# A graph network and expert layer on one core: score differences in PSUM, two-slot PSUM rings, and sums and lookups put in another order

## What was changed

- The four sums of an edge group are added one at a time between VectorE's other instructions (`add_sum`), and TensorE waits for two of them at a time.
- `apart` moves from SBUF to PSUM banks 4 and 5. The fourth difference of each group is made by ScalarE (`differences`, four activations) into banks 6 and 7. The sign of the source score is turned around, so that the difference is an addition. To free the four banks, both rings of the experts have two slots (banks 0 to 1 and 2 to 3).
- GpSimd fills half of `best` before its first gate-row fetch.
- The three constants of the interleaving change; the fetching back of expert results also waits for the last minimum.
- In the chunks, TensorE transposes one chunk further ahead, between the adding and the lookup, and the tile numbers loaded for a chunk's lookup are kept for its adding.

Left out of the diff: the names of two new semaphores, and the places where the turned sign enters (three instructions of the same size, and one small instruction more ahead of the gate table's store).

```diff
@@ -211,7 +211,6 @@
 mask = sb("mask", [128, RING, G, NP], bf16)
-apart = sb("apart", [128, 2, HG, NP])
@@ -249,6 +248,7 @@
 bank16 = lambda i: PS[:, i, :].bitcast(bf16)
+apart, apart_a = (PS[:, b:b + 2, 0:HG * NP].rearrange("p r (h n) -> p r h n", h=HG) for b in (4, 6))
 gate_sums = PS[:, 0:4, :].rearrange("p b n -> p (b n)")[:, 0:NT * SLOT].rearrange("p (t d) -> p t d", t=NT)
@@ -303,7 +303,7 @@
-FETCHED, MADE, FIRST = 5.02, 4.05, 14.0
+FETCHED, MADE, FIRST = 5.4, 4.1, 16.0
 due = lambda g: FIRST + FETCHED * (g + 1)
@@ -377,6 +377,7 @@
     sp.wait_ge(MS["out"], UNITS)
+    sp.wait_ge(GS["own"], T2)
     for t in range(BACK):
@@ -406,6 +407,8 @@
     meet(pool, 5)
+    pool.wait_ge(s_x_tab, NCH * LANDED)
+    nc.gpsimd.memset(best[:, NT // 2:, :, :], BIG).then_inc(GS["half"], 1)
     pool.wait_ge(GS["tab"], LANDED)
@@ -540,7 +543,7 @@
         for f in range(FC):
-            last = nc.scalar.activation(hid[:, m % RING, f, :], bank(m % RING)[:, f * NP:(f + 1) * NP], ACT.Gelu, bias=b1c[:, ex * FC + f:ex * FC + f + 1])
+            last = nc.scalar.activation(hid[:, m % RING, f, :], bank(m % 2)[:, f * NP:(f + 1) * NP], ACT.Gelu, bias=b1c[:, ex * FC + f:ex * FC + f + 1])
         last.then_inc(MS["gelu"], 1)
@@ -551,13 +554,28 @@
+    def differences(g):
...
+        c = g * G + G - 1
+        act.wait_ge(GS["mask"], g + 1)
+        act.wait_ge(s_rows[g % RING], (g // RING + 1) * 16 * G)
+        if g >= 2:
+            act.wait_ge(GS["own"], (g - 1) * G)
+        for h in range(HG):
+            last = nc.scalar.activation(apart_a[:, g % 2, h, :], mask[:, g % RING, G - 1, :], ACT.Identity, bias=GAT[:, c, NF + h:NF + h + 1])
+        last.then_inc(GS["differ"], 1)
...
         gelu(m)
-    for g in groups_before(UNITS, 1, FETCHED * 2):
-        masks(g)
+        for g in groups_before(m, 2, 0):
+            differences(g)
+    for g in groups_before(UNITS, 2, 0):
+        if g in groups_before(UNITS, 1, FETCHED * 2):
+            masks(g)
+        differences(g)
@@ -695,8 +713,9 @@
         pe.wait_ge(e["vals"], g + 1)
-        pe.wait_ge(e["sum"], (g + 1) * G)
         for j in range(G):
+            if j % 2 == 0:
+                pe.wait_ge(e["sum"], g * G + j + 2)
@@ -752,20 +771,20 @@
-        pe.wait_ge(MS["gelu"], m + 1)
+        pe.wait_ge(MS["gelu"], m + 3)
         for f in range(FC):
...
             for a in range(2):
-                last = nc.tensor.matmul(bank(ex)[:, f * NP:(f + 1) * NP], w1_sb[:, a, q * 128:(q + 1) * 128], yT[:, a, ds(t * NP, NP)],
+                last = nc.tensor.matmul(bank(ex % 2)[:, f * NP:(f + 1) * NP], w1_sb[:, a, q * 128:(q + 1) * 128], yT[:, a, ds(t * NP, NP)],
                                         start=(a == 0), stop=(a == 1))
...
-        pe.wait_ge(MS["evac"], m + 1)
+        pe.wait_ge(MS["evac"], m + 3)
         pe.wait_ge(MS["gelu"], m + 1 + RING)
         for f in range(FC):
-            last = nc.tensor.matmul(bank(RING + ex)[0:NP, 0:DM], hid[:, ex, f, :], w2_sb[:, ex * FC + f, :], start=(f == 0), stop=(f == FC - 1))
+            last = nc.tensor.matmul(bank(2 + ex % 2)[0:NP, 0:DM], hid[:, ex, f, :], w2_sb[:, ex * FC + f, :], start=(f == 0), stop=(f == FC - 1))
         last.then_inc(MS["out"], 1)
@@ -829,13 +848,18 @@
     pe.wait_ge(GS["adm"], 1)
-    for c in range(2):
-        look_up(c, tiles_of(c))
+    at = {0: tiles_of(0)}
+    look_up(0, at[0])
+    transposed_S2(2)
+    at[1] = tiles_of(1)
+    look_up(1, at[1])
     for c in range(NC):
+        if c + 3 < NC:
+            transposed_S2(c + 3)
         if c + 2 < NC:
-            transposed_S2(c + 2)
-            look_up(c + 2, tiles_of(c + 2))
-        add_messages(c, tiles_of(c))
+            at[c + 2] = tiles_of(c + 2)
+            look_up(c + 2, at[c + 2])
+        add_messages(c, at.pop(c))
@@ -1102,15 +1126,17 @@
-        def add_sums(g):
-            _, at = nc.values_load_multi_w_load_instructions(
+        def tiles_at(g):
+            return nc.values_load_multi_w_load_instructions(
                 tmap[0][0:1, ds(g * G, G)], engines=[v.engine], min_val=0, max_val=NT - 1,
-                skip_runtime_bounds_check_because="it counts up to 24 comparisons")
-            for j in range(G):
-                sums = flat(AGG[:, ds(at[j], 1), :])
+                skip_runtime_bounds_check_because="it counts up to 24 comparisons")[1]
...
+        def add_sum(g, at, j):
+            sums = flat(AGG[:, ds(at[j], 1), :])
+            if j % 2 == 0:
                 dve.wait_ge(e["agg"], g * GP + j // 2 + 1 + 2 * GP)
-                dve.wait_ge(e["sum"], g * G + j + G)
-                v.tensor_tensor(sums, bank(4 + j // 2)[0:NP, j % 2 * DV:(j % 2 + 1) * DV], sums, ALU.add).then_inc(e["sum"], 1)
+            dve.wait_ge(e["sum"], g * G + j + G)
+            v.tensor_tensor(sums, bank(4 + j // 2)[0:NP, j % 2 * DV:(j % 2 + 1) * DV], sums, ALU.add).then_inc(e["sum"], 1)
         build_S(0, 0)
@@ -1132,6 +1158,8 @@
+                if r > 0:
+                    at = tiles_at(g - 1)
                 dve.wait_ge(e["q"], g + 1)
@@ -1139,26 +1167,34 @@
                 some_tiles()
+                if r > 0:
+                    add_sum(g - 1, at, 0)
                 o.wait()
...
+                if r > 0:
+                    add_sum(g - 1, at, 1)
...
                 if r > 0:
-                    add_sums(g - 1)
+                    add_sum(g - 1, at, 2)
...
+                if r > 0:
+                    add_sum(g - 1, at, 3)
...
                 assert o.n == PER
-            add_sums(it * R1 + R1 - 1)
+            at = tiles_at(it * R1 + R1 - 1)
+            for j in range(G):
+                add_sum(it * R1 + R1 - 1, at, j)
         if l == 0:
@@ -1177,13 +1213,16 @@
     own.did(v.tensor_reduce(a_dst, by_head(t16b[:, :, :]), AX.X, ALU.add))
-    v.tensor_reduce(a_src, by_head(t16[:, :, :]), AX.X, ALU.add).then_inc(GS["diff"], 1)
+    own.did(v.tensor_reduce(t4[:, :, :], by_head(t16[:, :, :]), AX.X, ALU.add))
+    own.wait()
+    v.tensor_scalar(less_src, t4[:, :, :], -1.0, None, ALU.mult).then_inc(GS["diff"], 1)
     v.tensor_scalar(far[:, :], loc[1][:, 0:T2], -FAR, None, ALU.mult).then_inc(GS["far"], 1)
...
     dve.wait_ge(s_x_tab, NCH * LANDED)
-    own.did(v.memset(best[:, :, :, :], BIG))
-    own.wait()
+    own.did(v.memset(best[:, 0:NT // 2, :, :], BIG))
+    own.wait()
+    dve.wait_ge(GS["half"], 1)
@@ -1191,7 +1230,7 @@
         dve.wait_ge(MS["out"], m + 1)
-        v.tensor_tensor(ob[:, t % 2, ex, :], bank(RING + ex)[0:NP, 0:DM], b2_sb[:, ex, :], ALU.add).then_inc(MS["evac"], 1)
+        v.tensor_tensor(ob[:, t % 2, ex, :], bank(2 + ex % 2)[0:NP, 0:DM], b2_sb[:, ex, :], ALU.add).then_inc(MS["evac"], 1)
@@ -1202,17 +1241,20 @@
             n = g * G + j
-            if j < G:
+            if j < G - 1:
                 if n >= 2:
                     dve.wait_ge(GS["own"], n - 1)
-                v.tensor_tensor(apart[:, n % 2, :, :], mask[:, g % RING, j, :][:, None, :].broadcast_to([128, HG, NP]),
-                                GAT[:, n, NF:DG][:, :, None].broadcast_to([128, HG, NP]), ALU.subtract).then_inc(GS["apart"], 1)
+                v.tensor_tensor(apart[:, j % 2, :, :], mask[:, g % RING, j, :][:, None, :].broadcast_to([128, HG, NP]),
+                                GAT[:, n, NF:DG][:, :, None].broadcast_to([128, HG, NP]), ALU.add).then_inc(GS["apart"], 1)
             if j > 0:
                 m = best[:, ds(at[j - 1], 1), :, :].rearrange("p a h n -> p (a h) n")
-                dve.wait_ge(GS["apart"], n)
+                if j < G:
+                    dve.wait_ge(GS["apart"], g * (G - 1) + j)
+                else:
+                    dve.wait_ge(GS["differ"], g + 1)
                 if n >= 2:
                     dve.wait_ge(GS["own"], n - 1)
-                v.tensor_tensor(m, apart[:, (n - 1) % 2, :, :], m, ALU.min).then_inc(GS["own"], 1)
+                v.tensor_tensor(m, apart[:, (j - 1) % 2, :, :] if j < G else apart_a[:, g % 2, :, :], m, ALU.min).then_inc(GS["own"], 1)
@@ -1309,9 +1351,10 @@
     exponents(o, 0)
+    gate_S(2)
     for c in range(NC):
-        if c + 2 < NC:
-            gate_S(c + 2)
+        if c + 3 < NC:
+            gate_S(c + 3)
         dve.wait_ge(GS["exp"], c + 1)
```

More of the change, by code:

```diff
@@ L272, in graph_block_kernel @@
         s_kv = [[sem(f"s_kv{i}_{r}") for r in range(RB1)] for i in range(2)]
-        GS = {k: sem(f"s_g{k}") for k in ("mask", "own", "tr", "red", "adm", "S", "tr2", "ST", "look", "e", "exp", "msg", "agg", "own2", "tab", "far", "apart", "diff", "self", "var", "std", "s", "sexp")}
+        GS = {k: sem(f"s_g{k}") for k in ("mask", "own", "tr", "red", "adm", "S", "tr2", "ST", "look", "e", "exp", "msg", "agg", "own2", "tab", "far", "apart", "differ", "half", "diff", "self", "var", "std", "s", "sexp")}
         s_rows = [sem(f"s_rows{r}") for r in range(RING)]
@@ L1171, in _ @@
             h_ = hn[:, :, 0:NF]
-            a_src, a_dst, top = hn[:, :, NF:DG], adm[:, :, 0, :], adm[:, :, 1, :]
```

(9 more changed lines are left out.)

## The program it belongs to

```python
# twice (q1.. and q2..), on embeds = layernorm(x) @ W_P_w + W_P_b + W_pos
q, k, v = embeds[rows] @ qT, embeds[cols] @ kT, embeds[cols] @ vT      # 8 heads of 16
att = exp(clip(sum(q * k, per head), -10, 10))
agg = segment_sum(att * v, rows) / (segment_sum(att, rows) + 1e-8)
embeds = layernorm(agg + embeds)
x = x + embeds @ inv_w + inv_b
# gate and experts, on y = layernorm(x)
h = y @ W_gat                                                          # 4 heads x 4 experts
a_src, a_dst = (h * att_src).sum(-1), (h * att_dst).sum(-1)
e = leaky_relu(a_src[src] + a_dst[dst])                                # with self loops
ee = exp(e - segment_max(e, dst)[dst])
agg = segment_sum(h[src] * ee, dst) / (segment_sum(ee, dst) + 1e-16)
scores = layernorm(agg + b_gat).mean(heads);  top 2 of 4 -> softmax weights g
out = x + sum_e g_e * (gelu(y @ W1[e] + b1[e]) @ W2[e] + b2[e])
```

## The kernel as it stood

| what | before |
|---|---|
| median time | 2324.26 us |
| profiled execution, its span | 2321.94 us, 2320.1 us |
| busy: PE, PEld, DVE, ACT, POOL | 68%, 56%, 80%, 34%, 48% |
| POOL fetching key and value rows, L403 | x832, 976 ns each |
| POOL fetching gate rows, L417 | x280, 1056 ns each, each followed by 0.30 us |
| DVE difference L1208, minimum L1215 | x280 each, 676 ns and 674 ns; 15.1 us idle ahead of L1215 |
| DVE filling `best`, L1185 | x1, 10.47 us from 1654.82 us on |
| PE in the dense end of the expert stage, from 2058.75 to 2088.8 us | 1.78 us (L759) and 1.73 us (L768) a unit |
| last gate-row fetch starts | 2034.85 us |

### One profiled run, no edit

One profiled execution on the slowest core, in us unless ns is written; L12 is line 12 of the kernel. 1 busy time (PEld: TensorE's weight loads), 2 busy tenths in 40 slices (PEclk: granted clock), 3 DMA queues, 4 the chain that ended last, 5 costly groups with the idle time before them and its releaser, 6 DMA issues. The chain is left out here.

```text
span 2320.1 us, 37489 instructions
## 1 busy us (share of the span) xinstructions
PE 1572.1 (68%) x9434; PEld 1301.0 (56%) x9435; DVE 1852.3 (80%) x4340; ACT 779.0 (34%) x2118; POOL 1108.9 (48%) x1118
## 2 busy tenths in 40 slices
PE   0699375777767777456665676635988888897760
PEld 0355254666666666255565565523877777786650
DVE  8999838889888998667787877766599999967548
ACT  0699342333333333311111111112544444432220
POOL 0000004777777775067777777710377777700000
PEclk9999677788878878778877878756799999996555
DMA  4000012333333334133333333351011112227013
GB/s 88 1 0 0 0 34 75 104 102 103 103 102 104 102 104 78 44 100 105 107 103 105 103 104 105 103 107 55 17 34 35 35 34 43 34 37 197 1 38 107
DMA packets 67390, 165.53 MB, mean 71 GB/s; under 512 B 21249, under 2 KB 30451, under 8 KB 66974
## 3 DMA queue, kind: packets, MB, share of 16 engines
q0 software_dynamic: 48896, 111.99, 19.0%
q1 hardware_dynamic: 17558, 48.46, 7.4%
q10 hardware_dynamic: 770, 3.20, 0.4%
HBM read 137.72 MB, written 25.85 MB: 70 GB/s over the span
## 5 line engine op out<-in xcount | busy, mean ns | idle before, releaser
L403 POOL DMA_INDIRECT region_k<-kv_tab,idx x832 | 812.3, 976 | 706.0 <-SPq L284 453.1
L700 PE MATMUL PS<-region_v,region_x 128*125 128x136 f32 x1664 | 322.8, 351 | 127.2 <-DVE region_v L1152 125.9
L417 POOL DMA_INDIRECT region_c<-gate_tab,idx x280 | 295.8, 1056 | 220.3 <-DMA gate_tab<-hn 135.3
L700 PEld LDWEIGHTS PS<-region_v,region_x 128*125 128x125 f32 x1664 | 276.2, 242 | 168.2 <-DVE region_x L1113 139.9
L1113 DVE TENSOR_TENSOR region_x<-PS,region_x 125x136 f32 x832 | 249.4, 300 | 117.8 <-DVE region_x L1113 98.7
L725 PE MATMUL PS<-region_c,region_v 125*128 x1680 | 306.1, 340 | 0.5 <-ACT region_v L517 0.5
L725 PEld LDWEIGHTS PS<-region_c,region_v 125*128 125x128 f32 x1680 | 272.8, 246 | 0.8 <-issue 0.8
L526 ACT ACTIVATE region_v<-att 128x32 f32<-128x32 f32 x208 | 47.7, 229 | 643.5 <-DVE att L1143 643.5
L692 PE MATMUL PS<-ident,region_x 128*125 128x128 bf16 x848 | 113.1, 269 | 208.1 <-DVE region_x L1097 207.7
L768 PE MATMUL PS<-region_a,region_v 128*125 128x256 f32 x800 | 203.0, 399 | 60.6 <-ACT region_v L543 38.4
L692 PEld LDWEIGHTS PS<-ident,region_x 128*125 128x125 bf16 x848 | 83.8, 167 | 251.5 <-DVE region_x L1097 250.4
(11 more groups left out here) (226 smaller groups left out, 2391.2 us busy)
## 6 DMA issues: line engine op xcount, KB each, us to landing
region_k<-kv_tab,idx POOLq DMA_INDIRECT x832
expert_tab<-region_k SPq DMA_DIRECT2D x25, 448.0 KB
region_a<-expert_tab SPq DMA_DIRECT2D x13, 448.0 KB
kv_tab<-region_b SPq DMA_DIRECT2D x10, 560.0 KB
region_c<-gate_tab,idx POOLq DMA_INDIRECT x280, 2.5
region_x<-in_x SPq DMA_DIRECT2D x1, 2800.0 KB
x_tab<-region_x SPq DMA_DIRECT2D x5, 560.0 KB
region_x<-x_tab SPq DMA_DIRECT2D x1, 2800.0 KB
```

Of the source, the lines that this page charges most:

```text
L403: nc.gpsimd.indirect_dma_start(out=kv[:, g % RB1, j, :], out_offset=None, in_=kv_tab, in_offset=bass.IndirectOffsetOnAxis(ap=idx[0][:, g * ...
L417: nc.gpsimd.indirect_dma_start(out=GAT[:, c, :], out_offset=None, in_=gate_tab, in_offset=bass.IndirectOffsetOnAxis(ap=idx[1][:, c:c + 1], ...
L700: last = nc.tensor.matmul(bank(4 + j // 2)[0:NP, j % 2 * DV:(j % 2 + 1) * DV], S[:, rb, j, :], vals[:, par, j, :], start=True, stop=True)
```

## On the chip

The edit saved 1.0% of the run time.

The changed kernel takes 2300.62 us (median of 4 runs, 2299.55 to 2303.3) beside 2325.24 us for the kernel before; the ratio is 0.9896, 95% interval 0.9879 to 0.9913. It is 1.0% faster, inside the forecast range, with 20 us less gain than the point forecast. The difference is made of three large terms, one of them of the other sign than forecast.

A forecast was written before the change was run, and what follows sets the result against it. It took GpSimd to bound the edges, VectorE with GpSimd beside it the expert stage, and TensorE's waits to lengthen the chunks. 2324 - 3 - 18 - 19 = 2284, weighted to 2281 us, 8 in 10 between 2254 and 2306.

The forecast's parts named there:

- Edges: Attention edges: GpSimd is the limit; spreading the sums speeds up VectorE, which has room, gaining 3 us in the layers' tails.
- Expert stage, the pace: Expert stage: VectorE's 5.61 us per group and eviction falls to 5.2 us, one instruction going to ScalarE, one wait added.
- the limit put on it: Expert stage: GpSimd's fetches, starting some 5 us later at about 5.3 us a group, let groups end 10 to 20 us earlier.
- My reason for the shorter fetches: Expert stage: one SBUF operand fewer in each minimum stretches GpSimd's fetches less, 5.43 us a group falling to about 5.3.
- Expert stage, the tail: Expert stage after the groups end: remaining units follow at 3.5 us each; the whole stage was to lose 18 us.
- PSUM costs VectorE nothing: Expert stage: using PSUM instead of SBUF was expected to cost VectorE nothing visible.
- Chunks: Chunks: transposing further ahead and reusing tile numbers cut the 8.43 us cycle to 7.3 us, about 19 us less.
- The weight I gave to a higher clock: Chunks: a denser TensorE might raise the granted clock from 0.51; with a fully hidden load, this moved 2284 to 2281 us.
- The way to slower: Expert stage: two slots make every unit wait a whole group, 5.2 us; about 2383 us in all; slower given 0.05.

## Review

### Why the prediction was right in direction and 20 us off

The measured outcome is a gain of 25 us: an expert stage 40 us shorter and chunks 22 us shorter, less edge stages 40 us longer. I had taken off 18, 19 and 3 us for these three. That the forecast time is only 20 us off is in part luck: the edges gave 43 us less than forecast and the expert stage 22 us more, and the two errors cancel by half. The largest single part of the gain is that ScalarE took one difference in four from VectorE, which sets the pace of the expert stage. With that difference given back to VectorE the kernel took 2328.87 us, 0.9995 of the kernel before, where the change stands at 0.9896. The main cause of what is missing is the new order of the sums: with the old order put back the kernel took 2268.8 us, 0.9738 of the kernel before.

- **Edges: wrong.** I said that GpSimd is the limit of the attention edges, that spreading the sums speeds up VectorE, which has room, and counted 3 us of gain. GpSimd is the limit. The tails behind the layers' last fetches are 3.0 us shorter in this pair of profiled executions, but three further kernels with the same edge loop have them only 0.2 to 1.8 us shorter, so that this gain is hardly shown. The step that failed is that the limiting engine's time would stay as it was while VectorE's order changed. A fetch of GpSimd that starts while VectorE runs an instruction with two SBUF operands takes longer, by what is left of that instruction less 0.13 us, 0.3 us on average. In the kernel before, the building of S (the one-hot matrices of a group, from two operands in SBUF, 0.67 us) lay mostly between two starts: of 832 fetches 74 began during it, with 6.4 us over. Two sums put ahead of it made it start some 0.4 us later, on the start of the next fetch: 122 began during it, with 37.1 us over; the values' product, moved nearer, went from 3.9 to 20.4 us. The two layers, first to last fetch, took 1103.1 us for 1063.2 us, and 1061.2 us with the old order put back. The profile before held the sign: single fetches of 1.37 us among ones of 0.95 us, and a mean of 976 ns. I took the mean for a property of the fetch.
- **Expert stage, the pace: right, but not the limit put on it.** I had 5.61 us from one eviction of VectorE to the next, took one instruction off, put one wait on, and came to 5.2 us; measured 5.18 us. The minima took 368.7 us for 397.0 us, 28 us less, and with the fourth difference given back to VectorE they took 397.0 us again. I then cut this gain to 10 to 20 us for GpSimd, whose fetches I expected 5 us later and 5.3 us a group. A group of four fetches did take 5.3 us (4 times 1.014 and 0.305 us). But they began 5.6 us into the stage where they had begun 5.2 us into it, since the filling of half of `best` ran while the gate table was being written, and the minima ended 26 us earlier in the stage. My reason for the shorter fetches accounts for little: they went from 1056 to 1014 ns, and with three of four differences back in SBUF they took 1020 ns. GpSimd has no room left now, so that more work taken from VectorE would meet its fetches next; that was not tried.
- **Expert stage, the tail: mis-sized.** I let the remaining units follow at 3.5 us each and did not count how many remain. The new constants put more units beside the minima: behind the last minimum TensorE worked 10.8 us instead of 24.6 us. With the old constants alone in the changed kernel it worked 31.6 us there, and the kernel took 2313.34 us (0.9961), 16 us more in the stage. The term was 18 us and measured 40.1 us, 26.4 us of it from the earlier end of the minima and 13.7 us from the shorter tail. What GpSimd's filling of half of `best` is worth was not tried alone; the first minimum came 19.3 us into the stage for 17.4 us before, so that it did not let the minima begin earlier.
- **PSUM costs VectorE nothing: right, and it gives nothing.** With VectorE's three differences back in SBUF the kernel took 2301.84 us, 0.9876, no difference seen. PSUM matters only as the room it makes.
- **Chunks: right in size, for a partly different reason.** I predicted 7.3 us a cycle for 8.43 us, with one load of tile numbers of 1.1 us exposed. Measured 7.04 us in the lines below (2164.39 to 2171.43), 22.3 us less in the stage. No run takes this part of the change back alone, so what it brings is read from the timelines alone. In the chunks' timeline of the changed kernel the load is hidden, and TensorE waits 1.3 us at another place, for VectorE's one-hot matrix (L1272) ahead of the transposes (L820):

```profile
2163.11 1.23 DVE L1272 TENSOR_TENSOR region_v<-lane,loc 128x2048 bf16<-128x2048 bf16 x1 [2.78 <-PE PS L841]
...
2164.39 1.90 PE L820 MATMUL PS<-ident,region_v 128*128 128x128 bf16 x16 [1.32 <-DVE region_v L1272]
...
2166.08 1.93 PE L833 MATMUL PS<-adm,region_x 128*128 x16
...
2167.98 2.13 PE L841 MATMUL PS<-region_k,region_x 128*128 128x60 bf16 x16
...
2171.43 1.90 PE L820 MATMUL PS<-ident,region_x 128*128 128x128 bf16 x16 [1.32 <-DVE region_x L1272]
```

  The matrix waits for the adding of the chunk before (L841), as it reuses its buffer, so that it can't be made earlier without a further buffer. The weight I gave to a higher clock was not earned: it stayed at 0.51, the 1.2 GHz level.
- **The way to slower: it did not come.** I feared that two PSUM slots tie every unit to a group of VectorE, 5.2 us a unit. TensorE waited for VectorE's eviction 32.9 us in the 370 us from 1700 us on, at most 1.4 us at a time, and the 100 units took 4.0 us each. VectorE often makes two evictions in a row, which would keep a ring of two moving; that this is the reason was not tried.

### What to carry to other kernels

Where GpSimd's fetches set the pace, look at the spread of their durations and at what VectorE runs when one starts: here an instruction with two SBUF operands cost a fetch all that was left of it less 0.13 us, one with an operand in PSUM cost nothing, and four short ones with a scalar operand cost a tenth of one long one with two operands (3.5 for 37.1 us). Giving VectorE more room can move the costly ones onto the starts. Reordering an engine that has room is not free then; here it ate 40 us of a gain of 65. Where a program order interleaves two streams by constants, work out what each setting leaves at the end, since the tail runs at one engine's pace.

### What was not expected of the hardware

- The stretching depends on the fetch's start: a fetch of 0.95 us that has begun 0.2 us before a 0.68 us instruction with two SBUF operands stays 0.95 us, one that begins 0.13 us into it takes 1.37 us. In the changed kernel 107 fetches began while the building of S alone ran, with more than 0.15 us of it left, and all are longer, on average by what was left less 0.127 us. Where the two begin within 0.04 us of each other, either can come out ahead.
- `tensor_scalar` instructions hold a fetch by the same rule, and it is their shortness that makes it small: with S built by four of 128x125 f32 and 0.28 us each, 132 starts during them had 3.5 us over in all. `tensor_reduce` instructions of 0.67 us, with one operand in SBUF, do not hold it: 144 starts in the changed kernel had less than 0.1 us over in all.
- It goes the other way too. While GpSimd filled half of `best`, a `tensor_scalar` of VectorE took 3.24 us, ending 0.16 us after the filling; the same instruction took 0.29 us in the kernel before (1651.76). Another `tensor_scalar`, of 125x100 f32, took 0.26 us under the same filling (1691.78). From the timeline of the changed kernel:

```profile
1689.51 5.52 POOL L411 MEMSET region_x<- 128x6500 f32 x1 [128.18 <-ACTq L284]
...
1691.95 3.24 DVE L1219 TENSOR_SCALAR far<-loc 128x280 f32<-128x280 f32 x1
```

The Trainium skill, "SBUF — State Buffer", section "Who interferes with whom", says that a VectorE instruction in a two-port mode and one of GpSimd shut each other out, whichever starts first. The trace agrees for this pair, where GpSimd had started first, as far as the held instruction was in such a mode, which the trace does not name.
